# Macaron layer in fp32 on one core: another order for the last two rounds of the first stage, and finer steps on VectorE

## Chip, cores and metric

One core of a Trainium2 chip. The metric is the time of one execution in microseconds (us), as the device counts it; lower is better. Engines: PE (TensorE, matrix products), DVE (VectorE), ACT (ScalarE), POOL (GpSimd), SP (SyncE, which issues the transfers here). All data is fp32.

## What is computed

For x of 4 batches x 2048 tokens x 256 channels, with a layer norm ahead of each part:

```python
def ffn(x):                       # x_prev: the token before, zero for the first
    xr = mu_r * x + (1 - mu_r) * x_prev
    xk = mu_k * x + (1 - mu_k) * x_prev
    return sigmoid(xr @ W_r.T) * (square(relu(xk @ W_k.T)) @ W_v.T)

x = x + 0.5 * ffn(layernorm(x))
q, k, v = heads(layernorm(x) @ qkv_w.T + qkv_b)      # 16 heads of 16 channels
q, k = rotate(q, cos, sin), rotate(k, cos, sin)
x = x + softmax(q @ k.T / 4) @ v @ proj_w.T + proj_b
x = x + 0.5 * ffn(layernorm(x))
```

## The kernel before

**Programs.** Each engine has a program of its own, written out by hand as a Python function (`block.sync`, `gpsimd`, `scalar`, `vector`, `tensor`). An engine runs its instructions strictly in the order written; between engines only semaphores hold (`wait_ge`, `then_inc`). What is written earlier on an engine, and waits, holds everything behind it.

**First stage.** The 8192 tokens are 16 chunks of 512, four per batch. `ffn_steps` runs rounds c = 0 to 16. In round c, PE does FFN 1 of chunk c: `product_k` (L999), the transposes of the next chunk's input (`next_transpose`, L941), `product_r` (through `tokens_by`, L948), and at the end `value` (L948). Between them it does the attention input of chunk c-1: the transposes of its normalised input (`transpose_x2`, L941), `project_qk` (L1024, four units u of 128 rows: 0 and 1 are the queries' halves, 2 and 3 the keys'), `project_v`. DVE does `statistics` (one call for FFN 1 of chunk c+2, another for the attention input of chunk c, with POOL's `inverse_root` giving rstd and nmr behind each, L471 and L474), `mix` (xk and xr from a chunk and its neighbour, L774 to L786, two instructions for each of xk and xr), `rotate` (cosine products out of PSUM, L837; the sine products come from POOL, L484, and are added at L843 and L844), `combine` (L797, L800). A rotated value is kept in two parts, a high one of reduced precision (ACT, `high_halves`, L645) and the rest (DVE, `low_halves`, L850); SP stores both to HBM (`qk_scr`) and loads the heads from there. `rot` holds one chunk: the next `rotate` waits until the low halves are stored (`lo_st`).

**Maxima ahead.** A softmax row needs its maximum before its exponentials, so a head's scores are computed twice: once for the maxima (PE, `max_pair`, L971, two matmuls of 512 keys, then `maximum` on DVE, L808, over 1024 scores), and again in the head. A head has 32 such pairs. From round 8 on each round carries four of them, named A to D here: A behind the first two projection units, B behind units 2 and 3, C in the middle of the value product, D at its end. All use the PSUM banks 0 and 1, which `next_transpose` uses too, so each waits for the maximum before it (`mxd`). `AHEAD_UNITS` (20) and `EARLY_PAIRS` (42) say how many run ahead of the heads: all of head 0, and ten pairs of head 1, which is the first head of batch 1 and needs chunks 4 to 7 stored and loaded.

**The tail.** Round 15 issues the load of batch 1's first head (`first_load(1)`: eight transfers and two of ones); round 16 has only the attention input of chunk 15, behind four pairs of head 1 and the transposed shift of head 0 (`transpose_shift`, L1086: the negated maxima, stored by SP into the head's slot as two more rows of the score product). Then chunk 15's low halves, three pairs, the loads of batch 2.

**Heads.** 64 heads (n), 16 steps each. A step has four score matmuls (L1122), the exponentials on ACT (L713), four value products (L1149) and two pairs of maxima of the next head but the last ones (of the one after it). The shift of the next head is transposed two steps after its last maximum. FFN 2 follows.

## Time and profile before

| | us |
|---|---|
| median of 3 runs (lowest, highest) | 3412.09 (3411.7, 3415.65) |
| the profiled execution | 3410.8 |
| its span in the profile | 3408.4 |

| engine | busy, us | share |
|---|---|---|
| PE | 3340.8 | 98% |
| VectorE | 2928.3 | 86% |
| ScalarE | 2488.7 | 73% |
| GpSimd | 560.4 | 16% |

The profile shows one execution. Its span leaves out 2.4 us around the program. Busy time is an average over stages with different limits, so the first stage (to about 460 us) is read by itself: a timeline row gives start, length, engine, line and operation, and in brackets how long the engine stood idle before it and which instruction released it.

### The profile page before, as it was taken

What the parts mean: (1) busy time and instruction counts of PE and PEld (TensorE: products, weight loads), DVE (VectorE), ACT (ScalarE), POOL (GpSimd) and SP (SyncE); (2) the same over time, 40 slices, a digit from 0 to 9 for tenths busy, and PEclk for the clock granted to TensorE, in tenths of its full rate; (3) what the DMA queues carried; (4) which work ended last, traced back from release to release, by engine and by line L of the source; (5) the groups of instructions that cost most, each with busy time, mean ns of one, the idle gap of its engine ahead of it and who ended that gap; (6) DMA issues with size and microseconds to landing.
All of it is one profiled execution on the core that took longest, in us unless ns stands there. A gap on an engine that the chain in (4) does not pass through costs nothing.

```text
span 3408.4 us, 50295 instructions
## 1 busy us (share of the span) xinstructions
PE 3340.8 (98%) x19008; PEld 1470.8 (43%) x19008; DVE 2928.3 (86%) x3272; ACT 2488.7 (73%) x4825; POOL 560.4 (16%) x601
## 2 busy tenths in 40 slices
PE   7989889999999999999999999999999999999999
PEld 5655533333333333333333333333333333333477
DVE  7878778888888888888888888888888888888587
ACT  4655457777777777777777777777777777777743
POOL 3433311111111111111111111111111111111100
PEclk9999989999999999999999999999999999999999
DMA  5233221111111111111111111111111111110011
GB/s 200 105 113 109 104 90 51 40 41 41 42 42 42 42 42 40 41 42 42 42 42 42 42 42 42 41 40 41 41 40 41 40 40 40 40 40 19 1 50 50
DMA packets 196065, 177.62 MB, mean 52 GB/s; under 512 B 136560, under 2 KB 166512, under 8 KB 183280
## 3 DMA queue, kind: packets, MB, share of 16 engines
q1 hardware_dynamic: 194720, 173.56, 16.0%
q8 instruction: 150, 2.46, 0.3%
q10 hardware_dynamic: 1104, 0.85, 0.1%
q14 instruction: 91, 0.75, 0.1%
HBM read 121.84 MB, written 50.33 MB: 51 GB/s over the span
## 4 chain that ended last, share of the span: by engine, by line
PE 94%; DVE 2%; DMA 1%; issue 1%; ACT 1%; SPq 1%; POOL 0%; DVEq 0%; ACTq 0%
PE ps L1122 33%; PE ps L1149 30%; PE ps L971 15%; PE ps L948 7%; PE ps L1024 3%; PE ps L999 3%; PE ps L1162 2%; PE ps L941 1%; DMA qk_scr<-rot 1%; PE ps L1156 1%; DMA k_slot<-qk_scr 1%; DVE rot L850 1%; DVE bn L746 0%; ACT probs L713 0%; PE ps L1086 0%
## 5 line engine op out<-in xcount | busy, mean ns | idle before, releaser
L808 DVE TENSOR_REDUCE mx<-ps 128x1 f32<-128x1024 f32 x2048 | 2411.7, 1219 | 321.1 <-PE ps L971 319.2
L713 ACT ACTIVATE probs<-ps 128x512 f32<-128x512 f32 x4096 | 2114.2, 606 | 464.1 <-PE ps L1122 458.4
L1122 PE MATMUL ps<-q_slot,k_slot 50*128 50x512 f32 x4096 | 1496.9, 448 | 1.3 <-ACT probs L713 1.3
L971 PE MATMUL ps<-k_slot,q_slot 48*128 48x512 f32 x4096 | 1234.6, 445 | 18.2 <-DVE mx L808 10.1
L1122 PEld LDWEIGHTS ps<-q_slot,k_slot 50*128 50x128 f32 x4096 | 679.6, 185 | 1212.2 <-ACT probs L713 1096.2
L1149 PE MATMUL ps<-probs,vsl 128*32 128x512 f32 x8192 | 1091.9, 605 | 1.0 <-ACT probs L713 0.9
L971 PEld LDWEIGHTS ps<-k_slot,q_slot 48*128 48x128 f32 x4096 | 514.6, 185 | 92.9 <-DVE mx L808 31.3
L514 POOL TENSOR_TENSOR rowsum<-oT,minus_one 128x16 f32<-128x16 f32 x64 | 186.4, 2913 | 796.1 <-DVE oT L897 796.1
L1149 PEld LDWEIGHTS ps<-probs,vsl 128*32 128x32 f32 x8192 | 161.2, 108 | 252.6 <-ACT probs L713 153.2
L531 POOL TENSOR_TENSOR xres<-y_sb,xres 128x256 f32<-128x256 f32 x64 | 47.3, 739 | 763.9 <-ACT y_sb L693 763.9
L592 ACT ACTIVATE relu<-ps 128x512 f32<-128x512 f32 x64 | 38.2, 597 | 152.0 <-PE ps L999 152.0
L506 POOL CAST shift<-negmax 128x16 fp32r<-128x16 f32 x64 | 12.6, 196 | 805.8 <-DVE negmax L815 805.8
L1024 PE MATMUL ps<-x2T,w_qkv 128*128 128x512 f32 x256 | 120.2, 614 | 12.7 <-DVE rot L837 7.6
L999 PE MATMUL ps<-xk,w_k 128*128 128x512 f32 x256 | 118.4, 606 | 5.1 <-DVE xr_even L786 5.1
L471 POOL TENSOR_TENSOR rstd<-veps,minus_half 128x4 f32<-128x4 f32 x48 | 73.1, 1522 | 301.0 <-DVE veps L758 301.0
L948 PE MATMUL ps<-w_v,kact 128*128 128x256 f32 x512 | 118.1, 381 | 2.2 <-ACT kact L599 1.7
L948 PEld LDWEIGHTS ps<-w_v,kact 128*128 128x128 f32 x512 | 96.5, 190 | 17.7 <-ACT kact L599 2.1
L837 DVE SCALAR_TENSOR_TENSOR rot<-ps,b_qk,cos_t 128x512 f32<-128x512 f32 x64 | 48.0, 751 | 64.9 <-ACT qkpre L630 58.7
L484 POOL TENSOR_TENSOR prod<-qkpre,sin_t 128x512 f32<-128x512 f32 x64 | 83.1, 1320 | 124.3 <-ACT qkpre L630 124.3
L630 ACT ACTIVATE qkpre<-ps,b_qk 128x512 f32<-128x512 f32 x64 | 44.0, 687 | 70.0 <-PE ps L1024 70.0
L746 DVE BATCH_NORM_STATS2 bn<-xres 128x6 f32<-128x256 f32 x192 | 67.2, 413 | 25.1 <-issue 24.5
L693 ACT ACTIVATE y_sb<-ps 128x256 f32<-128x256 f32 x64 | 24.6, 384 | 73.9 <-PE ps L1162 73.9
(60 smaller groups left out, 1575.8 us busy)
## 6 DMA issues: line engine op xcount, KB each, us to landing
q_slot<-qk_scr SPq DMA_DIRECT2D x128, 256.0 KB
k_slot<-qk_scr SPq DMA_DIRECT2D x128, 256.0 KB
qk_scr<-high SPq DMA_DIRECT2D x32, 512.0 KB, 4.7
qk_scr<-rot SPq DMA_DIRECT2D x32, 512.0 KB, 3.7
q_slot<-qk_scr SPq DMA_DIRECT2D x128, 128.0 KB
k_slot<-qk_scr SPq DMA_DIRECT2D x128, 128.0 KB
v_scr<-vout SPq DMA_DIRECT2D x16, 512.0 KB, 3.0
out<-xres SPq DMA_DIRECT2D x16, 512.0 KB, 2.9
```

Of the source, the lines that this page charges most:

```text
L471: nc.gpsimd.tensor_tensor(rstd[:, w, :], veps[:, w, :], minus_half[:, :], ALU.pow).then_inc(s_rstd, 1)
L484: last = nc.gpsimd.tensor_tensor(prod[:, a, half, :], qkpre[:, a, 1 - half, :], sin_t[:, span], ALU.mult)
L514: nc.gpsimd.tensor_tensor(rowsum[:, :], oT[:, :, HD], minus_one[:, :], ALU.pow).then_inc(rs_s, 1)
L713: nc.scalar.activation(probs[:, s % 2, j, :], bank(("score", n, s, j)), ACT.Exp, scale=SCALE).then_inc(exps, 1)
L808: nc.vector.tensor_reduce(mx[:, b % 2, pair // 2, pair % 2:pair % 2 + 1], m_ps[:, k:k + 2, :].rearrange("p a n -> p (a n)"), AX.X, ALU.max ...
L948: last = nc.tensor.matmul(to[:, t // 2, (t % 2) * DIM:(t % 2 + 1) * DIM], lhsT[:, ko, t * P:(t + 1) * P], w[:, ko, cols], start=ko == 0, s ...
L971: return nc.tensor.matmul(m_ps[:, kc % 2 if PAIRS * n + u // 2 < EARLY_PAIRS else kc, :], q_slot[n % BATCH][rows, qb * P:(qb + 1) * P].bit ...
L999: last = nc.tensor.matmul(k_ps[:, mo, :], w_k[:, ko, mo * P:(mo + 1) * P], xk[:, par, ko, :], start=ko == 0, stop=ko == KO - 1)
L1024: last = nc.tensor.matmul(k_ps[:, u % 2, :], w_qkv[:, ko, u * P:(u + 1) * P], x2T[:, ko, :], start=ko == 0, stop=ko == KO - 1)
L1122: nc.tensor.matmul(bank(("score", n, s, j)), k_slot[b][rows, s * P:(s + 1) * P].bitcast(F32R), q_slot[b][rows, j * 512:(j + 1) * 512].bitc ...
L1149: last = nc.tensor.matmul(o_ps[VCOLS * j:VCOLS * (j + 1), :], vsl[:, n % BATCH, s, :], probs[:, s % 2, j, :], start=s == 0, stop=s == KB - 1)
L1162: last = nc.tensor.matmul(to, attnT[:, ko, :], w_p[:, ko, :], start=ko == 0, stop=ko == KO - 1)
```

## The change

In all rounds of the first stage:
- `mix` is split. `mix_k` (xk) stays in its place, `mix_r` (xr) comes between the first two cosine products and maximum A. `product_k` waits for xk alone, `product_r` for xr.
- The subtract of the low halves is two instructions of half the size, each stored when done, with a semaphore for queries and one for keys; `rotate` waits for each half on its own.
- Maximum D comes ahead of the statistics that stood before it.

For the last two rounds ACT, DVE and PE have an order written out by hand (`last_steps`, LAST = 15). Chunk 15's attention input gets other homes, its rotated values in `xnT` and its transposed input in `relu`, so that it doesn't wait for chunk 14's. Its high halves are taken by ACT in step 1 of head 0, its low halves by GpSimd, and their stores come behind the loads of batch 2. The load of batch 1's first head is parted in keys, then queries, and the ones later; the values of head 1 are loaded by quarters in rounds 11 to 14; `bias_values(0)` comes in round 14. `AHEAD_UNITS` is 16: 40 pairs run ahead of the heads, 35 of them in banks 0 and 1 and five behind the first three scores of head 0, in four banks. The waits for all stores stand at head 1.

```diff
-AHEAD_UNITS = 20
+AHEAD_UNITS = 16
...
-EARLY_PAIRS = PAIRS + AHEAD_UNITS // 2
+EARLY_PAIRS = PAIRS + 3
+LAST = CHUNKS - 1
...
+        rot_last = xnT[:, :, :, :].rearrange("p a k n -> p (a k n)")[:, 0:4 * CHUNK].rearrange(
+            "p (a f n) -> p a f n", a=2, f=2)
...
             def store_low(c):
-                sp.wait_ge(low_s, c + 1)
                 for a in range(2):
-                    store_part(c, a, 1, rot[:, a, :, :], lo_st)
+                    sp.wait_ge(low_s, 2 * c + 1 + a)
+                    store_part(c, a, 1, rotated(c)[:, a, :, :], lo_st[a])
...
-                if c >= 2:
+                if 2 <= c < CHUNKS:
                     store_low(c - 2)
...
+                if c == LAST:
+                    batch_stored(1)
+                    sp.wait_ge(f1.rps, 2 * LAST)
+                    for half in (0, TILE):
+                        load_keys(0, 1, half)
+                    sp.wait_ge(f1.kps, 2 * CHUNKS)
+                    for half in (0, TILE):
+                        load_queries(0, 1, half)
                 if c == CHUNKS:
-                    store_shift(0, 0)
-                if c >= 1:
+                    store_high(LAST - 1)
+                    store_low(LAST - 1)
+                    store_v(LAST)
+                elif c >= 1:
                     store_v(c - 1)
-                    store_high(c - 1)
+                    if c == LAST:
+                        store_shift(0, 0)
+                    else:
+                        store_high(c - 1)
+                if EARLY_STEP + 3 <= c < LAST:
+                    load_values(1, c - EARLY_STEP - 3, 4)
...
             ffn_steps(step1, 1)
-            store_low(CHUNKS - 1)
-            first_load(2)
-            load_values(1, 0, 1)
+            sp.wait_ge(rot_s, 2 * CHUNKS)
+            batch_stored(2)
+            load_head(0, 2)
+            load_ones(1)
+            store_high(LAST)
+            store_low(LAST)
+            load_ones(2)
...
+
+            def last_low_halves():
+                pool.wait_ge(high_s, 2 * CHUNKS)
+                pool.wait_ge(low_s, 2 * LAST)
...
+                    part = rot_last[:, a, :, :]
+                    nc.gpsimd.tensor_tensor(part.bitcast(F32R), part, high[:, 2 * a:2 * a + 2, :], ALU.subtract).then_inc(low_s, 1)
...
+                if c == LAST - 1:
+                    bias_values(0)
...
-            bias_values(0)
+            last_low_halves()
...
+            def last_steps():
+                relu_k(f1, LAST)
+                square_k(f1, LAST)
+                normalise(LAST - 1, 1, xn2, nmr_a, tps_a, xn_a)
+                ffn_r(f1, LAST, 0)
+                ffn_r(f1, LAST, 1)
+                evacuate_x2T(LAST - 1)
+                evacuate_qk(LAST - 1, 0)
+                normalise(LAST, 1, xn2, nmr_a, tps_a, xn_a)
+                evacuate_v(LAST - 1)
+                evacuate_unit(LAST - 1, 2)
+                evacuate_x2T(LAST)
+                evacuate_unit(LAST - 1, 3)
+                copy_shift(0, t_ps[:, 0, :])
+                evacuate_unit(LAST, 0)
+                high_halves(LAST - 1, 0)
+                evacuate_unit(LAST, 1)
+                high_halves(LAST - 1, 1)
+                evacuate_v(LAST)
+                evacuate_qk(LAST, 1)
+
...
+                    if n == 0 and s == 1:
+                        high_halves(LAST, 0)
+                        high_halves(LAST, 1)
...
+            def mix_r(f, c):
+                par = c % 2
                 dve.wait_ge(f.mixk, c + 1)
                 for ko in range(KO):
                     last = nc.vector.scalar_tensor_tensor(out=xr[par][:, ko, :], in0=xr[par][:, ko, :], scalar=mus[:, 0, ko:ko + 1],
                                                           in1=xnT[:, par, ko, 0:CHUNK], op0=ALU.mult, op1=ALU.add)
                 last.then_inc(f.mix, 1)
...
+                    if c:
+                        dve.wait_ge(lo_st[a], 16 * c)
+                    cosine_product(c, 2 * a)
+                    cosine_product(c, 2 * a + 1)
+                    if a == 0 and has(c + 2):
+                        mix_r(f1, c + 2)
                     early_maximum(c + 1, 1)
...
             def low_halves(c):
-                dve.wait_ge(high_s, 2 * c + 2)
-                whole = rot[:, :, :, :].rearrange("p a f n -> p (a f) n")
-                nc.vector.tensor_tensor(whole.bitcast(F32R), whole, high[:, :, :], ALU.subtract).then_inc(low_s, 1)
+                for a in range(2):
+                    dve.wait_ge(high_s, 2 * c + 1 + a)
+                    part = rot[:, a, :, :]
+                    nc.vector.tensor_tensor(part.bitcast(F32R), part, high[:, 2 * a:2 * a + 2, :], ALU.subtract).then_inc(low_s, 1)
...
-                early_maximum(c, 2 if c == CHUNKS else 0)
                 if has(c - 2):
                     low_halves(c - 2)
                 if has(c + 1):
-                    mix(f1, c + 1)
-                if c == CHUNKS:
-                    early_maximum(c, 2)
+                    mix_k(f1, c + 1)
                 if has(c - 1):
                     rotate(c - 1)
-                if has(c):
-                    combine(f1, c)
-                    dve.wait_ge(f1.out, 2 * c + 2)
-                    statistics(c, 1, bn_a, stats_a, veps_a, nmr_a)
-                    early_maximum(c, 1)
-
-            ffn_steps(step1, 1)
+                elif has(c + 1):
+                    mix_r(f1, c + 1)
+                combine(f1, c)
+                early_maximum(c, 1)
+                dve.wait_ge(f1.out, 2 * c + 2)
+                statistics(c, 1, bn_a, stats_a, veps_a, nmr_a)
+
+            def last_steps():
+                early_maximum(LAST, 1)
+                low_halves(LAST - 2)
+                early_maximum(LAST, 2)
+                combine(f1, LAST)
+                dve.wait_ge(f1.out, 2 * CHUNKS)
+                statistics(LAST, 1, bn_a, stats_a, veps_a, nmr_a)
+                for a in range(2):
+                    dve.wait_ge(lo_st[a], 16 * (LAST - 1))
+                cosine_product(LAST - 1, 0)
+                cosine_product(LAST - 1, 1)
+                early_maximum(LAST, 1)
+                add_sines(LAST - 1, 0)
+                cosine_product(LAST - 1, 2)
+                cosine_product(LAST - 1, 3)
+                early_maximum(CHUNKS, 1)
+                add_sines(LAST - 1, 1)
+                cosine_product(LAST, 0)
+                cosine_product(LAST, 1)
+                early_maximum(CHUNKS, 1)
+                low_halves(LAST - 1)
+                early_maximum(CHUNKS, 1)
+                cosine_product(LAST, 2)
+                cosine_product(LAST, 3)
+                add_sines(LAST, 0)
+                maximum(1, 1, EARLY_PAIRS - PAIRS)
+                add_sines(LAST, 1)
+                for pair in range(EARLY_PAIRS - PAIRS + 1, AHEAD_UNITS // 2):
+                    maximum(1, 1, pair)
+
+            for c in range(LAST):
+                step1(c)
+            last_steps()
...
+                if n == 1:
+                    for a in range(2):
+                        dve.wait_ge(lo_st[a], 16 * CHUNKS)
+                    dve.wait_ge(hi_st, HALF_ST * CHUNKS)
+                    dve.wait_ge(v_st, V_ST * CHUNKS)
...
-                pe.wait_ge(f.mix, c + 1)
+                pe.wait_ge(f.mixk, c + 1)
...
             def product_r(f, c, first_stage):
+                pe.wait_ge(f.mix, c + 1)
...
@@ -1077,17 +1200,43 @@
                     project_qk(c - 1, 1)
                     early_max(c, 1)
                     project_v(c - 1)
-                if has(c):
-                    value(f1, c, True)
+                value(f1, c, True)
                 early_max(c, 1)
+
+            def last_steps():
+                product_k(f1, LAST, True)
+                early_max(LAST, 1)
+                product_r(f1, LAST, True)
+                early_max(LAST, 1)
+                transpose_x2(LAST - 1)
+                early_max(LAST, 1)
+                value(f1, LAST, False)
+                project_qk(LAST - 1, 0)
+                early_max(LAST, 1)
+                project_v(LAST - 1)
+                project_unit(LAST - 1, 2)
+                transpose_x2(LAST)
+                project_unit(LAST - 1, 3)
+                pe.wait_ge(mxd, PAIRS)
+                transpose_shift(0, t_ps[:, 0, :])
+                project_unit(LAST, 0)
+                pe.wait_ge(shiftT_s, 1)
+                early_max(CHUNKS, 1)
+                project_unit(LAST, 1)
+                early_max(CHUNKS, 1)
+                project_v(LAST)
+                project_unit(LAST, 2)
+                early_max(CHUNKS, 1)
+                project_unit(LAST, 3)

...
-            for j in range(QC - 1):
-                score_unit(0, 0, j)
+            max_pair(1, 2 * (EARLY_PAIRS - PAIRS))
+            for u in range(2 * (EARLY_PAIRS - PAIRS) + 2, AHEAD_UNITS, 2):
+                max_pair(1, u)
```

Three places of the order. On VectorE, in a round with maxima, from the low halves on; L850 is the low half, L774 to L781 the first parts of `mix`, L786 xr, L837 the cosine products, L808 a maximum, L843 and L844 the sines. Before:

```order
L850 TENSOR_TENSOR rot<-rot,high 128x2048
L774 COPY xnT<-xnT 128x2
L778 TENSOR_TENSOR xr_even<-xnT 128x1024
L781 SCALAR_TENSOR_TENSOR xk<-xr_even,mus,xnT 128x512 x2
L786 SCALAR_TENSOR_TENSOR xr_even<-xr_even,mus,xnT 128x512 x2
L837 SCALAR_TENSOR_TENSOR rot<-ps,b_qk,cos_t 128x512 x2
L808 TENSOR_REDUCE mx<-ps 128x1
L837 SCALAR_TENSOR_TENSOR rot<-ps,b_qk,cos_t 128x512 x2
L808 TENSOR_REDUCE mx<-ps 128x1
```

After (the same operations at L950, L859 to L866, L874, L921, L900, L928 and L929):

```order
L950 TENSOR_TENSOR rot<-rot,high 128x1024 x2
L859 COPY xnT<-xnT 128x2
L863 TENSOR_TENSOR xr_even<-xnT 128x1024
L866 SCALAR_TENSOR_TENSOR xk<-xr_even,mus,xnT 128x512 x2
L921 SCALAR_TENSOR_TENSOR rot<-ps,b_qk,cos_t 128x512 x2
L874 SCALAR_TENSOR_TENSOR xr_even<-xr_even,mus,xnT 128x512 x2
L900 TENSOR_REDUCE mx<-ps 128x1
L921 SCALAR_TENSOR_TENSOR rot<-ps,b_qk,cos_t 128x512 x2
L900 TENSOR_REDUCE mx<-ps 128x1
```

The low halves are two instructions, and xr stands behind the first two cosine products, ahead of maximum A.

On VectorE at the end of such a round, from maximum C (first row) on, with `combine` and the statistics. Before:

```order
L808 TENSOR_REDUCE mx<-ps 128x1
L797 SCALAR_TENSOR_TENSOR gate<-gate,ps 128x512
L800 SCALAR_TENSOR_TENSOR xres<-gate,xres 128x512
L797 SCALAR_TENSOR_TENSOR gate<-gate,ps 128x512
L800 SCALAR_TENSOR_TENSOR xres<-gate,xres 128x512
L741 MEMSET stand_in 128x1
L746 BN_STATS bn<-xres 128x6 x4
L741 MEMSET stand_in 128x1
L751 BN_AGGR mv<-bn 128x2 x4
L757 TENSOR_SCALAR nmean<-mv 128x4
L758 TENSOR_SCALAR veps<-mv 128x4
L808 TENSOR_REDUCE mx<-ps 128x1
```

After:

```order
L900 TENSOR_REDUCE mx<-ps 128x1
L889 SCALAR_TENSOR_TENSOR gate<-gate,ps 128x512
L892 SCALAR_TENSOR_TENSOR xres<-gate,xres 128x512
L889 SCALAR_TENSOR_TENSOR gate<-gate,ps 128x512
L892 SCALAR_TENSOR_TENSOR xres<-gate,xres 128x512
L900 TENSOR_REDUCE mx<-ps 128x1
L826 MEMSET stand_in 128x1
L831 BN_STATS bn<-xres 128x6 x4
L826 MEMSET stand_in 128x1
L836 BN_AGGR mv<-bn 128x2 x4
L842 TENSOR_SCALAR nmean<-mv 128x4
L843 TENSOR_SCALAR veps<-mv 128x4
```

Maximum D stood behind the statistics of the attention input and now stands ahead of them.

On PE, in the tail; L971 is a pair of maxima, L1086 the shift, L941 the transposes of chunk 15, L1024 its projections, L948 with w_qkv its values, L1122 scores of head 0. Before:

```order
L971 MATMUL ps<-k_slot,q_slot 128x512 x6
L1086 MATMUL ps<-idf,shift 32x128
L971 MATMUL ps<-k_slot,q_slot 128x512 x4
L941 MATMUL ps<-idf,xn 128x128 x8
L1024 MATMUL ps<-x2T,w_qkv 128x512 x4
L971 MATMUL ps<-k_slot,q_slot 128x512 x2
L1024 MATMUL ps<-x2T,w_qkv 128x512 x4
L971 MATMUL ps<-k_slot,q_slot 128x512 x2
L948 MATMUL ps<-w_qkv,x2T 128x256 x8
L971 MATMUL ps<-k_slot,q_slot 128x512 x8
L1122 MATMUL ps<-q_slot,k_slot 128x512 x4
L971 MATMUL ps<-k_slot,q_slot 128x512 x2
```

After (the same at L1099, L1234, L1069, L1152, L1076, L1271), from the shift's transpose on:

```order
L1234 MATMUL ps<-idf,shift 32x128
L1152 MATMUL ps<-relu,w_qkv 128x512 x2
L1099 MATMUL ps<-k_slot,q_slot 128x512 x2
L1152 MATMUL ps<-relu,w_qkv 128x512 x2
L1099 MATMUL ps<-k_slot,q_slot 128x512 x2
L1076 MATMUL ps<-w_qkv,relu 128x256 x8
L1152 MATMUL ps<-relu,w_qkv 128x512 x2
L1099 MATMUL ps<-k_slot,q_slot 128x512 x2
L1152 MATMUL ps<-relu,w_qkv 128x512 x2
L1271 MATMUL ps<-q_slot,k_slot 128x512 x3
L1099 MATMUL ps<-k_slot,q_slot 128x512 x10
L1271 MATMUL ps<-q_slot,k_slot 128x512
```

Chunk 15's transposes and its first unit stand ahead of the first pair of batch 1; three pairs come singly between its projections, and five behind the first scores of head 0.

## Rows read from the trace of the kernel before

**Rows 1.** windows: start:end, length, busy time (count) of each engine, PEclk, DMA share, GB/s

```profile
338.30:365.27 26.97, 25.34 (x98) 15.69 (x96) 23.48 (x48) 15.01 (x26) 9.65 (x8) 1.00 0.27 99
392.28:427.09 34.81, 24.57 (x90) 14.87 (x88) 22.34 (x46) 12.08 (x20) 9.85 (x10) 0.92 0.39 141
427.09:466.56 39.47, 27.45 (x88) 14.01 (x89) 25.30 (x23) 13.88 (x25) 6.40 (x6) 0.68 0.33 117
```

**Rows 2.** waits of PE, 40 to 190 us: total, times, longest

```profile
PE ps L1024 <- DVE rot L837: 1.8, 6, 0.6
```

**Rows 3.** timeline, round 8: start, length, engine, line, operation [idle before <-releaser]

```profile
206.05 3.06 SPq L365 DMA_DIRECT2D qk_scr<-rot  x2
...
215.56 1.41 DVE L837 SCALAR_TENSOR_TENSOR rot<-ps,b_qk,cos_t 128x512 f32<-128x512 f32 x2 [5.94 <-DMA qk_scr<-rot]
...
216.36 5.50 PE L1024 MATMUL ps<-x2T,w_qkv 128*128 128x512 f32 x8 [5.78 <-DVE rot L837]
```

**Rows 4.** timeline, round 12

```profile
341.97 1.22 DVE L808 TENSOR_REDUCE mx<-ps 128x1 f32<-128x1024 f32 x1
...
342.14 1.01 POOL L471 TENSOR_TENSOR rstd<-veps,minus_half 128x4 f32<-128x4 f32 x1 [9.06 <-DVE veps L758]
...
343.28 1.06 PE L941 MATMUL ps<-idf,xn 128*128 128x128 f32 x8 [1.28 <-issue]
...
347.64 1.04 PE L941 MATMUL ps<-idf,xn 128*128 128x128 f32 x8
...
350.22 1.42 DVE L786 SCALAR_TENSOR_TENSOR xr_even<-xr_even,mus,xnT 128x512 f32<-128x512 f32 x2
...
353.49 2.51 POOL L484 TENSOR_TENSOR prod<-qkpre,sin_t 128x512 f32<-128x512 f32 x2 [4.70 <-ACT qkpre L630]
...
354.12 1.21 DVE L808 TENSOR_REDUCE mx<-ps 128x1 f32<-128x1024 f32 x1
...
356.68 0.51 PE L971 MATMUL ps<-k_slot,q_slot 48*128 48x512 f32 x2
...
360.52 0.68 DVE L844 TENSOR_TENSOR rot<-rot,prod 128x512 f32<-128x512 f32 x1
```

**Rows 5.** timeline, a round without maxima, and in FFN 2

```profile
96.97 2.94 POOL L484 TENSOR_TENSOR prod<-qkpre,sin_t 128x512 f32<-128x512 f32 x2 [1.40 <-ACT qkpre L630]
...
97.60 1.20 DVE L843 TENSOR_TENSOR rot<-rot,prod 128x512 f32<-128x512 f32 x1
...
98.72 1.75 DVE L844 TENSOR_TENSOR rot<-rot,prod 128x512 f32<-128x512 f32 x1
...
3231.91 1.90 DVE L786 SCALAR_TENSOR_TENSOR xr_odd<-xr_odd,mus,xnT 128x512 f32<-128x512 f32 x2
```

**Rows 6.** timeline, round 13

```profile
370.20 2.22 POOL L474 TENSOR_TENSOR nmr<-nmean,rstd 128x4 f32<-128x4 f32 x1
...
372.45 2.08 ACT L614 ACTIVATE xn<-xres,nmr,rstd 128x256 f32<-128x256 f32 x4 [0.44 <-POOL nmr L474]
```

**Rows 7.** timeline, the tail of the first stage and head 0

```profile
400.44 0.69 SPq L383 DMA_DIRECT2D q_slot<-qk_scr  x1
...
427.09 0.79 PE L971 MATMUL ps<-k_slot,q_slot 48*128 48x512 f32 x2 [7.75 <-DMA k_slot<-qk_scr]
...
441.89 3.70 PE L1024 MATMUL ps<-x2T,w_qkv 128*128 128x512 f32 x8
...
460.78 1.01 PE L971 MATMUL ps<-k_slot,q_slot 48*128 48x512 f32 x2
...
466.56 1.06 PE L1149 MATMUL ps<-probs,vsl 128*32 128x512 f32 x8
```

**Rows 8.** windows: the step of head 62 that holds no maxima

```profile
3176.28:3178.89 2.61, 2.16 (x13) 0.63 (x13) 1.70 (x3) 2.07 (x6) 0.73 (x3) 1.00 0.00 0
```

**Rows 9.** timeline, a head of stage 2

```profile
710.83 1.32 SPq L399 DMA_DIRECT2D q_slot<-shiftT  x2
...
718.59 0.62 PE L1122 MATMUL ps<-q_slot,k_slot 50*128 50x512 f32 x2
```

More of the change, by code:

```diff
@@ L273, in macaron @@
         high_s, low_s = sem("high_s"), sem("low_s")
-        hi_st, lo_st, v_st = sem("hi_st"), sem("lo_st"), sem("v_st")
+        hi_st, v_st = sem("hi_st"), sem("v_st")
+        lo_st = [sem(f"lo_st{a}") for a in range(2)]
         HALF_ST, V_ST = 2 * 16, 16
@@ L788, in mix @@
                 last.then_inc(f.mix, 1)
+            def mix(f, c):
+                mix_k(f, c)
+                mix_r(f, c)
             def combine(f, c):
@@ L1058, in step1 @@
             def step1(c):
[L1059 to L1070 removed]
+                product_k(f1, c, True)
+                next_transpose(f1, c + 1)
+                product_r(f1, c, True)
                 if has(c - 1):
@@ L1087, in transpose_shift @@
                                     idf[:, :]).then_inc(cps, 1)
-            ffn_steps(step1, 1)
-            early_max(CHUNKS, 3)
+            for c in range(LAST):
+                step1(c)
+            last_steps()
             def bank_free(turn):
```

175 lines of the change are left out of this document (91 added, 84 removed).

## Prediction

> **What bounds the kernel now.** I read the page's first part, then a table of busy time by stage, then the waits of TensorE (PE) in each stage and the timeline around each wait. PE is busy in nearly all of the span (the table above), so a change outside PE's own work can only remove or add gaps of PE. In a round with maxima PE is busy 25.34 of 26.97 us and VectorE 23.48 [rows 1]: two engines with little to spare. The tail of the first stage is another matter: in the 34.81 us from the last FFN 1 product PE works 24.57, in the next 39.47 us 27.45, at a granted clock of 0.68 [rows 1]. There PE waits for transfers and for VectorE. The heads and FFN 2 hold no such gaps, and the change hardly touches them. So four stretches are priced: rounds 2 to 7, round 8, rounds 9 to 14, and the tail up to the second step of head 0. The profiled execution took 3410.8 us (span 3408.4), 1.3 below the median of 3412.1; the sum is made against 3410.8 and 1.3 is added at the end.
>
> **Rounds 2 to 7.** PE waits for the cosine products six times, 1.8 us in all [rows 2], since the last part of `mix` stands ahead of them on VectorE. Split off, `mix_r` runs behind them, so the waits go. What would be late next are the second cosine pair and the sines; they wait for ScalarE and GpSimd, and the 0.2 to 0.3 us a round is covered there. Term **-1.5** (0 to -1.8).
>
> **Round 8.** SP's store of low halves (3.06 us to issue two transfers) stands behind head 0's load; VectorE waits 5.94 us for it and PE 5.78 [rows 3]. With two subtracts and a semaphore for each half, the first cosine pair waits for the first transfer alone, so it starts by about half of the 3.06, or 1.5, earlier; the load ahead stays. Term **-1.5** (0, if the two land together, to -3.1).
>
> **Rounds 9 to 13, what is gained.** Ahead of `next_transpose` PE stands 1.28 us, since it needs the bank that the maximum at 341.97 reads [rows 4]. With that maximum ahead of the statistics the gap closes. But the statistics come 1.2 us later, and through rstd, nmr and normalisation they lead to the x2 transposes (347.64). Six of these 1.28 us gaps stand in rounds 9 to 14. Walking the chain: the statistics, done at 341.97, now end near 343.2; rstd takes 1.01 and nmr some 0.2 [rows 4], the four normalisations 2.08 [rows 6], and some 0.3 lie between the engines, so PE transposes at about 346.8: 0.85 earlier, not 1.28. That is -0.85 a round.
>
> **Rounds 9 to 13, what is lost.** `mix_r` costs 1.42 (350.22) and used to run ahead of the projections; now it stands between the first cosine pair and maximum A. GpSimd begins its sine products right then (353.49, two in 2.51) [rows 4]. How a VectorE instruction with two SBUF inputs fares beside that is seen elsewhere: the sine additions that ran under GpSimd's products took 1.20 and 1.75 [rows 5], against 0.68 alone (360.52) [rows 4]; and this very instruction pair took 1.90 instead of 1.42 in FFN 2, where GpSimd adds an output tile at that moment [rows 5]. Bounds for `mix_r` are thus 1.42 and 1.42 + 1.6 = 3.0. I take 3.0, since row 97.60 is the same partner, of the same length, in the same position. Maximum A then ends at 354.12 + 1.21 + 3.0 - 0.85 = 357.5, and PE, which wants the banks for pair B at 356.68 - 0.85 = 355.8, waits 1.65. Net 0.80 a round, five rounds: **+4.0**. Without the stretch maximum A ends at 355.9, the wait is 0.1 and the rounds give -0.75 x 5 = -3.7. That is the widest pair of bounds in this sum. Behind the waiting PE stand projection v and the value products; VectorE has 3.5 us of the round to spare [rows 1], so the wait isn't paid twice. Two row facts keep it from being worse: the cosine products beside GpSimd aren't stretched, and the second sine product no longer meets the sine additions, which gives VectorE about 0.6 back.
>
> The Trainium skill, "SBUF — State Buffer", section "Who interferes with whom", says that VectorE instructions with two SBUF inputs and GpSimd instructions that read SBUF exclude one another for a whole instruction, and that issue order decides which one blocks. The trace agrees (1.75 against 0.68). By it alone each half of `mix_r` would wait for a whole sine product, and the price would be some 0.2 us a round above mine, +5 in place of +4.0, as an estimate. The same rule speaks against the new place of `mix_r`.
>
> **Round 14.** There are no statistics of a later chunk here that part the low-half subtract from rstd and nmr, which now run beside it. Such a meeting is seen at 370.20, where nmr took 2.22 and ScalarE waited 0.44 for it [rows 6]. The x2 transposes come 0.3 later (up to 1.6), and pair B waits 1.65 as above: **+1.9** (+0.3 to +3.2).
>
> **The tail.** Before: the first load of batch 1's head is issued at 400.44, PE gets its first pair at 427.09 after 7.75 us of waiting, 26.65 after the issue; the second value product of head 0 starts at 466.56, 39.47 after that [rows 7]. After: chunk 15's products are done while the load is under way. The loads are issued some 0.4 us later in the round (the maximum and the shorter stores ahead of them) and are the same eight transfers; I take 26.65 again, since nothing shows them faster (bound: 5 us less, for PE can't use them sooner). For in the new order PE does about 28 us of matmuls at full clock (by the columns: 3.7 each for `product_k`, `product_r`, `value`, the two projection pairs and v of chunk 14, 1.85 for one unit of chunk 15, 1.06 for each of two groups of transposes, and four pairs), from the last FFN 1 product to the first pair of batch 1, arrives some 5 us ahead of the load, and waits. From the release the path is: that pair, 0.79, at half clock; projections 1, 2 and 3 of chunk 15 at 3.70/2 each (441.89) = 5.55, projection v with as many columns as two units 3.7, two pairs of 0.51 [rows 4] 1.0; 1.8 more while the clock is low, by the same eight matmuls that took 5.50 after a 5.78 us wait [rows 3] and 3.70 otherwise [rows 7]: 12.8 together. Then VectorE's chain: the cosine product 0.7 (1.41 for two, [rows 3]) and as much for ScalarE's evacuation ahead of it, two sine additions under GpSimd 2.95 [rows 5], two free ones of 0.68 [rows 4] 1.36, four maxima of 1.21, together 10.6 (rounded up). Then head 0's first two steps as before, 460.78 to 466.56, 5.8 [rows 7]. Sum 29.2 against 39.47: -10.3; with the 0.4 of later issue **-9.9** (-7.5, if PE's wait lasts longer and the slow clock lies on the projections longer; -14.9, if the load came while PE still works). What was cut: four pairs that alternated with VectorE, a low half and its stores on the path, and chunk 15's projections behind the load.
>
> What covers the moved parts: the low halves on GpSimd and the high halves in step 1 lie under head 0's scores, and their stores, which SP issues behind batch 2's loads, are first needed by head 3. `bias_values(0)` in round 14 lies in GpSimd's idle time. If it met `mix_r` or a low half, the price is its one operation, within round 14's bound.
>
> **The end.** `AHEAD_UNITS` 16 for 20 moves two pairs of a head from one step to another. The step without maxima in head 62 takes 2.61 like the others [rows 8], so they cost no PE time in the heads. The shift is transposed one step later. In head 62 and in head 1, whose shift store comes behind two queued loads, this may wait a little: **+0.7** (0 to +3).
>
> **The sum.** -1.5 - 1.5 + 4.0 + 1.9 - 9.9 + 0.7 = -6.3. From 3410.8 that is 3404.5, and with the 1.3 up to the median 3405.8. Own range, with the smaller bounds: 3400 to 3412.
>
> **Rivals.**
> 1. `mix_r` isn't stretched, since GpSimd loses the meeting instead. For it: the lock could fall to whichever is first, and VectorE is nearly as early. Against: rows 5 show VectorE losing three times. The rounds then give -3.7 and round 14 +0.4: the sum is -15.5, 3397. Chance 0.12.
> 2. The tail gives less: the load lands as late as before and the half clock then covers all of projections, v and pairs. For it: the granted clock of 0.68 over 39 us [rows 1]. The 12.8 becomes 0.8 + 10.25 x 1.5 (5.50 to 3.70) = 16.2 and VectorE's chain stays; -6.5 in place of -9.9, 3409. With it belongs a load that lands 2 us later through the larger v loads beside it: 3411. Chance 0.16.
> 3. Slower: the shift store of every head. It is now one step, 2.61, later. Today SP issues it at 710.83 for a score at 718.59 [rows 9], 7.76 us ahead, of which 1.32 go into the issue; 6.4 are left for the landing, and 3.8 after the change. If it takes longer, each of some 60 heads waits; with 0.3 us each that is 18 us against a gain of 6.3: 3424. For it: the landing has no row of its own, and value loads share the queue. Against: the store is small, and today no head waits. It decides from 0.1 us a head. Chance 0.08.
> 4. The change does not do what it says: PE's gap before `next_transpose` stays, since the release there is the transposes' normalised input, not the maximum. The rounds then give +1.65 x 5 = +8.2 in place of +4.0: 3410. Chance 0.08.
>
> **How the numbers follow.** 0.56 for the forecast, and 0.12, 0.16, 0.08, 0.08 for the rivals. 0.2% is 6.8 us, about what a measurement of this kernel can tell from no change; the bound is 3405.3, just below the forecast. Of the forecast's 0.56 some 0.28 lie below it; with rival 1 faster has 0.40. The rest of the forecast and rivals 2 and 4 give 0.52 for no change, rival 3 gives 0.08 for slower. The range is from rival 1's 3397, less 2 for the tail's larger bound, to 3413, above rival 2.
>
> **What would show it.** Right: no 1.28 us gap before the next chunk's transposes in rounds 9 to 14, x2 transposes 0.85 earlier, `mix_r` near 3.0 in rounds 9 to 13, PE waiting about 1.65 for maximum A ahead of pair B, rounds of 27.8 us; PE 5 us idle before the first pair of batch 1, and 29 us from there to the second value product. Wrong: `mix_r` at 1.42, a release of PE in the tail that is not a load, a wait for the shift in the heads.

## The result and the profile after

| | before | after |
|---|---|---|
| median, us (lowest, highest; 8 runs each) | 3413.70 (3410.51, 3417.11) | 3405.01 (3401.56, 3408.54) |
| span of the profiled execution | 3408.4 | 3399.7 |

The ratio is 0.9975, 95% interval 0.9966 to 0.9984: 8.7 us less. Forecast were 3405.8, a change of -6.3. The difference lies just beyond the 0.2% that counted as no change (the interval reaches from 0.16% to 0.34%). The forecast gave no change 0.52, and faster 0.40. One execution of a later kernel, the one with the low halves in one instruction, ran at a granted clock of 0.885 and took 3548.93; its ratio leaves that execution out.

The stages of the profiled executions, from the start of one FFN 1 product (`product_k`) to the next, and then by the value products of the heads (us; "again" is the changed kernel unedited, from the first experiment):

| stage | before | after | again | difference (after) | forecast |
|---|---|---|---|---|---|
| start to the end of round 1 | 56.01 | 53.79 | 53.39 | -2.2 | none |
| rounds 2 to 7 | 141.33 | 139.04 | 139.03 | -2.3 | -1.5 |
| round 8 | 33.05 | 31.02 | 31.13 | -2.0 | -1.5 |
| rounds 9 to 13 | 134.88 | 138.00 | 137.94 | +3.1 | +4.0 |
| round 14 | 27.01 | 28.54 | 28.53 | +1.5 | +1.9 |
| tail, to head 0's third step | 76.89 | 66.20 | 65.38 | -10.7 | -9.9 |
| from there to step 13 of head 2 | 115.50 | 116.58 | 115.80 | +1.1 | in +0.7 |
| from there to the last value product | 2636.96 | 2639.75 | 2637.73 | +2.8 | in +0.7 |

The windows of the changed kernel that answer to [rows 1] (start:end, length, busy time of PE, PEld, DVE, ACT, POOL with counts, PEclk, DMA share, GB/s): a round with maxima, the tail to PE's release, and from there to head 0's second value product.

```profile
306.65:334.25 27.60, 25.45 (x98) 15.72 (x96) 24.07 (x49) 15.03 (x26) 8.84 (x8) 1.00 0.28 97
390.39:424.20 33.81, 28.75 (x104) 17.81 (x103) 20.73 (x45) 14.82 (x27) 10.78 (x11) 0.95 0.36 129
424.20:452.76 28.56, 22.59 (x71) 10.46 (x72) 23.35 (x23) 10.99 (x18) 9.06 (x6) 0.70 0.30 105
```

A round has grown from 26.97 to 27.60 while PE's work stayed the same. In the tail 4.2 us more of PE's work lies ahead of the release (28.75 against 24.57). Behind it PE is busy 22.59 us in place of 27.45 and stands idle 5.97 in place of 12.02. The timeline of that round with maxima (round 12) shows both halves of its story, as [rows 4] did:

```profile
310.19 1.04 PE L1069 MATMUL ps<-idf,xn 128*128 128x128 f32 x8
...
314.96 1.09 PE L1069 MATMUL ps<-idf,xn 128*128 128x128 f32 x8 [0.28 <-ACT xn L670]
...
320.88 2.95 POOL L524 TENSOR_TENSOR prod<-qkpre,sin_t 128x512 f32<-128x512 f32 x2 [5.11 <-ACT qkpre L687]
321.50 2.87 DVE L874 SCALAR_TENSOR_TENSOR xr_odd<-xr_odd,mus,xnT 128x512 f32<-128x512 f32 x2
...
324.30 1.21 DVE L900 TENSOR_REDUCE mx<-ps 128x1 f32<-128x1024 f32 x1
...
325.65 0.50 PE L1099 MATMUL ps<-k_slot,q_slot 48*128 48x512 f32 x2 [1.52 <-DVE mx L900]
```

PE's gap of 1.28 ahead of `next_transpose` (310.19) is gone, and the x2 transposes (314.96) wait 0.28 for their normalised input: they now start 8.31 after the round's first product, against 9.34 before (347.64 - 338.30). Then xr takes 2.87 beside GpSimd's products, which take 2.95 themselves, maximum A is late, and pair B waits 1.52.

The rows of the tail, to [rows 7], and of head 1:

```profile
399.13 0.69 SPq L400 DMA_DIRECT2D k_slot<-qk_scr  x1
...
424.20 0.49 PE L1099 MATMUL ps<-k_slot,q_slot 48*128 48x512 f32 x2 [3.52 <-issue]
...
452.76 1.93 PE L1298 MATMUL ps<-probs,vsl 128*32 128x512 f32 x8
...
456.59 1.06 PE L1298 MATMUL ps<-probs,vsl 128*32 128x512 f32 x8
...
527.62 1.34 SPq L419 DMA_DIRECT2D q_slot<-shiftT  x2
...
534.17 0.50 PE L1271 MATMUL ps<-q_slot,k_slot 50*128 50x512 f32 x2 [1.00 <-issue]
```

PE is released 25.07 after the first issue and has waited 3.52; head 0's second value product comes 28.56 after that, but still takes 1.93, at half clock, so the third step comes 1.2 late (not so in the second profile of this kernel, where the step took 2.61 as later ones do). At 534.17 stands a wait that the kernel before did not have: head 2's scores, 6.55 after SP issued the shift that they need.

Between the release and the second value product PE ends its projections at 436.32 and then waits for VectorE, 0.91 for a cosine product and 3.19, 1.54 and 0.34 for maxima. The longest of these:

```profile
441.81 0.80 PE L1099 MATMUL ps<-k_slot,q_slot 48*128 48x512 f32 x2 [3.19 <-DVE mx L900]
```

### The profile page after: what moved, and what is told of

Read it like the earlier page. It is cut to its first block, busy times and chain, and to the rows that moved or that the text cites. A ratio compares the mean times of both kernels' runs of the same rounds, so it can differ in the third digit from the quotient of the medians.

```text
span 3399.7 us, 50344 instructions
## 1 busy us (share of the span) xinstructions
PE 3342.8 (98%) x19008; PEld 1471.6 (43%) x19008; DVE 2936.2 (86%) x3286; ACT 2487.9 (73%) x4825; POOL 556.3 (16%) x603
## 4 chain that ended last, share of the span: by engine, by line
PE 94%; DVE 2%; issue 1%; ACT 1%; POOL 0%; DMA 0%; SPq 0%; ACTq 0%; POOLq 0%; DVEq 0%
PE ps L1271 32%; PE ps L1298 30%; PE ps L1099 16%; PE ps L1076 7%; PE ps L1152 3%; PE ps L1127 2%; PE ps L1311 2%; PE ps L1069 1%; PE ps L1305 1%; DVE mx L900 1%; ACT probs L798 0%; PE ps L1234 0%; DVE gate L889 0%; ACT xn L670 0%; DVE bn L831 0%
## 5 line engine op out<-in xcount | busy, mean ns | idle before, releaser
L900 DVE TENSOR_REDUCE mx<-ps 128x1 f32<-128x1024 f32 x2048 | 2411.4, 1218 | 330.4 <-PE ps L1099 328.0
L1271 PE MATMUL ps<-q_slot,k_slot 50*128 50x512 f32 x4096 | 1497.7, 448 | 2.8 <-issue 1.0
L1099 PE MATMUL ps<-k_slot,q_slot 48*128 48x512 f32 x4096 | 1234.0, 445 | 18.6 <-DVE mx L900 14.2
L1271 PEld LDWEIGHTS ps<-q_slot,k_slot 50*128 50x128 f32 x4096 | 679.3, 185 | 1216.1 <-ACT probs L798 1095.5
L1099 PEld LDWEIGHTS ps<-k_slot,q_slot 48*128 48x128 f32 x4096 | 516.3, 185 | 92.6 <-issue 33.2
L1076 PE MATMUL ps<-w_v,kact 128*128 128x256 f32 x512 | 119.5, 385 | 2.7 <-ACT kact L655 1.7
L1152 PE MATMUL ps<-x2T,w_qkv 128*128 128x512 f32 x240 | 111.7, 610 | 8.6 <-ACT x2T L681 4.8
L512 POOL TENSOR_TENSOR rstd<-veps,minus_half 128x4 f32<-128x4 f32 x48 | 61.2, 1276 | 311.8 <-DVE veps L843 311.8
L1076 PEld LDWEIGHTS ps<-w_v,kact 128*128 128x128 f32 x512 | 97.7, 192 | 18.7 <-issue 2.5
L921 DVE SCALAR_TENSOR_TENSOR rot<-ps,b_qk,cos_t 128x512 f32<-128x512 f32 x60 | 43.5, 744 | 39.1 <-ACT qkpre L687 33.7
```

What stands on the lines that cost most here:

```text
L900: nc.vector.tensor_reduce(mx[:, b % 2, pair // 2, pair % 2:pair % 2 + 1], m_ps[:, k:k + 2, :].rearrange("p a n -> p (a n)"), AX.X, ALU.max ...
L1076: last = nc.tensor.matmul(to[:, t // 2, (t % 2) * DIM:(t % 2 + 1) * DIM], lhsT[:, ko, t * P:(t + 1) * P], w[:, ko, cols], start=ko == 0, s ...
L1099: return nc.tensor.matmul(m_ps[:, kc % 2 if PAIRS * n + u // 2 < EARLY_PAIRS else kc, :], q_slot[n % BATCH][rows, qb * P:(qb + 1) * P].bit ...
L1152: last = nc.tensor.matmul(k_ps[:, u % 2, :], w_qkv[:, ko, u * P:(u + 1) * P], transposed_x2(c)[:, ko, :], start=ko == 0, stop=ko == KO - 1)
L1271: nc.tensor.matmul(bank(("score", n, s, j)), k_slot[b][rows, s * P:(s + 1) * P].bitcast(F32R), q_slot[b][rows, j * 512:(j + 1) * 512].bitc ...
```

## Experiments

Each edit is made to the changed kernel. The theory at the outset: the tail gave the gain; rounds 9 to 14 lost because xr stands beside GpSimd's sine products and ahead of maximum A.

**Again, unedited.**

> The changed kernel once more, without an edit. In its first profile a head took 43.36 us against 43.33 before, in all 59 heads from head 2 to head 60, 1.9 us in sum, with no wait of PE that explains it. If that belongs to the change, it appears again here, within 0.01 us a head. If it belongs to the execution, this profile shows a head of another length, such as 43.33, and the time moves by about 2 us.

Measured: median 3408.08 of 11 runs (3397.78 to 3411.58), ratio to before 0.9979 [0.9970, 0.9987]. From head 2 to the end of the heads it took 2637.73, 2.0 less than the first profile: the longer heads belong to that execution, not to the change. What stays of it is 0.8, around head 62. The spread of 14 us, wider than that of the kernel before, stayed open here.

**Xr behind maximum A; xr between the first two cosines; xr with xk again.**

```diff
-                    if a == 0 and has(c + 2):
-                        mix_r(f1, c + 2)
                     early_maximum(c + 1, 1)
+                    if a == 0 and has(c + 2):
+                        mix_r(f1, c + 2)
```

> One edit: xr is mixed behind maximum A, not ahead of it. Theory: in rounds 9 to 13 the two xr instructions took 2.87 us in place of 1.42, since GpSimd's sine products run beside them, and so maximum A, and PE's pair B behind it, came 1.52 us late. Behind maximum A they hold back nothing that PE needs soon: no wait ahead of pair B, a round of about 26.1 us in place of 27.60 (before the change 26.97), round 14 about 27.0 in place of 28.54, and a time some 9 us lower, near 3396. Rival: the rounds are longer because the statistics now stand behind maximum D, so that the x2 transposes are late; then they stay near 27.6 and the time near 3405. Second rival: xr delays the second cosine pair and maximum B, and PE waits ahead of pair C in place of pair B: a round near 27, 3402.

```diff
                     cosine_product(c, 2 * a)
+                    if a == 0 and has(c + 2):
+                        mix_r(f1, c + 2)
                     cosine_product(c, 2 * a + 1)
-                    if a == 0 and has(c + 2):
-                        mix_r(f1, c + 2)
```

> One edit: xr is mixed between the first and the second cosine product, where GpSimd has not yet begun its sine products. Theory: most of the two instructions then runs alone, near 1.5 us in place of 2.87, maximum A ends before PE wants pair B (by some 0.5 us), a round is 26.1 to 26.4 us and the time 3396 to 3398. Rival: what counts is that 1.42 us of work stand ahead of maximum A at all, stretched or not; then pair B still waits some 0.1 to 1.5 us and the round stays over 26.9. In rounds 2 to 7 the second cosine comes late, so up to 0.3 us a round of PE's old wait for it may return (2 us).

```diff
                     mix_k(f1, c + 1)
+                    mix_r(f1, c + 1)
...
-                elif has(c + 1):
-                    mix_r(f1, c + 1)
...
-                    if a == 0 and has(c + 2):
-                        mix_r(f1, c + 2)
```

> The split of mix is undone: xr directly behind xk, ahead of the cosine products, as before the change; product_r still waits for xr and product_k for xk alone. Theory: rounds 9 to 13 fall to about 26.1 us, since maximum D stays ahead of the statistics and pair B does not wait (7.5 us), round 14 by 1.5, and rounds 2 to 7 get their waits for the cosine products back (2.3 us). The start-up, where PE's first product came 1.75 us earlier and round 0 was 0.47 shorter, keeps its gain, since that product waits for xk alone. Sum -6.7, near 3398. Rival: the rounds of maxima owe their length to the statistics' place; then only losses remain, near 3407.

**The sine products wait for xr**, so that VectorE keeps the changed order:

```diff
                 pool.wait_ge(qev, 4 * c + 2 + 2 * a)
+                if a == 0 and has(c + 2):
+                    pool.wait_ge(f1.mix, c + 3)
```

> One edit: GpSimd's first sine product of a chunk waits until xr is mixed; VectorE's order is that of the changed kernel. Theory: it is GpSimd's work at the same time, not xr's place, that makes the two instructions 2.87 us long; they take 1.42, pair B waits 0.1 us or not at all, rounds 9 to 13 fall from 27.6 to about 26.2 us; the sine products end some 1.2 us later, which the sine additions behind maximum B hide. The time falls to 3398 to 3401, if the stretch behind the tail gives back what it gave back with xr behind maximum A. Rival: xr is slow at this place for another reason, such as the PSUM traffic or the cosine products: 2.9 us and rounds of 27.6.

| | after | behind A | between | with xk | sines wait |
|---|---|---|---|---|---|
| median, us | 3405.01 | 3398.13 | 3400.03 | 3399.79 | 3399.14 |
| ratio to before | 0.9975 | 0.9952 | 0.9960 | 0.9960 | 0.9959 |
| xr, two instructions | 2.87 | 1.96 | 1.41 | 1.42 | 1.41 |
| rounds 2 to 7 | 139.04 | 139.03 | 140.63 | 140.86 | 141.30 |
| rounds 9 to 13 | 138.00 | 130.00 | 130.00 | 131.14 | 130.60 |
| round 14 | 28.54 | 26.96 | 26.96 | 26.96 | 27.08 |
| head 0's third step to step 13 of head 2 | 116.58 | 123.09 | 121.27 | 117.43 | 120.14 |

The last kernel is the sharpest, since nothing on VectorE moved. Its round 12:

```profile
321.26 1.41 DVE L876 SCALAR_TENSOR_TENSOR xr_odd<-xr_odd,mus,xnT 128x512 f32<-128x512 f32 x2
322.59 1.22 DVE L902 TENSOR_REDUCE mx<-ps 128x1 f32<-128x1024 f32 x1
322.80 3.74 POOL L526 TENSOR_TENSOR prod<-qkpre,sin_t 128x512 f32<-128x512 f32 x3 [7.27 <-issue]
323.72 0.74 DVE L923 SCALAR_TENSOR_TENSOR rot<-ps,b_qk,cos_t 128x512 f32<-128x512 f32 x1
323.95 0.49 PE L1101 MATMUL ps<-k_slot,q_slot 48*128 48x512 f32 x2
```

In the same place, without GpSimd beside it, xr takes 1.41, and pair B (323.95) waits for nothing. So it is GpSimd's work at the same time that cost the rounds 7.4 us (8.0 with xr elsewhere), and the rival of the late statistics falls: they stand behind maximum D in all four kernels, and the rounds are 26.0 to 26.2. The cosine and the maximum beside GpSimd keep their 0.74 and 1.22. With xr ahead of the second cosine, with xk, or with the sines held, rounds 2 to 7 lost 1.6 to 2.3. How much of the gain reaches the whole time is less clear: the medians fell by 5 to 7 against the first measurement of the changed kernel (3405.01), by 8 to 10 against the second (3408.08). In the single profiled executions the stretch from head 0 to head 2 took 0.9 to 6.5 more than in the first profile; the last experiments below look at that.

**Maximum D behind the statistics again.**

```diff
-                early_maximum(c, 1)
                 dve.wait_ge(f1.out, 2 * c + 2)
                 statistics(c, 1, bn_a, stats_a, veps_a, nmr_a)
+                early_maximum(c, 1)
```

> One edit: maximum D stands behind the statistics again, all else as changed. Theory: PE's 1.28 us gap ahead of next_transpose comes back in rounds 9 to 14, the x2 transposes come some 0.85 us later, so a round is 28.4 us in place of 27.6, and the time is some 4 to 5 us higher, near 3409.5. Rival: the move gained nothing, since the statistics it delays are what the x2 transposes wait for; then rounds stay at 27.6 and the time at 3405.

Measured: 3409.03 (0.9993 [0.9984, 1.0002]); rounds 9 to 13 142.87, 28.57 each, with the gap of 1.28 back. The move is worth 1.0 us a round, 4.9 in these five.

**Low halves in one instruction.**

```diff
-                for a in range(2):
-                    dve.wait_ge(high_s, 2 * c + 1 + a)
-                    part = rot[:, a, :, :]
...
+                dve.wait_ge(high_s, 2 * c + 2)
+                whole = rot[:, :, :, :].rearrange("p a f n -> p (a f) n")
+                nc.vector.tensor_tensor(whole.bitcast(F32R), whole, high[:, :, :], ALU.subtract).then_inc(low_s, 2)
```

> One edit: the low halves of a chunk are subtracted by one instruction again, and both stores are issued behind it; each half keeps its own semaphore. Theory: of the 2.0 us that round 8 became shorter, the part that came from an earlier first subtract (1.1 us) is lost, the part from the semaphore for each half stays; elsewhere nothing changes: +1, near 3406. Rival: all of it came from the semaphores: 0, 3405. A third: the one instruction meets GpSimd's rstd once instead of twice and the x2 transposes of later rounds come earlier: -1.

Measured: 3409.28 (0.9992 [0.9983, 1.0001]). Round 8 lost 1.1, as expected (32.18). Round 14 lost 3.0 (31.51), which no theory had:

```profile
368.53 2.28 DVE L949 TENSOR_TENSOR rot<-rot,high 128x2048 fp32r<-128x2048 f32 x1
368.70 2.98 POOL L512 TENSOR_TENSOR rstd<-veps,minus_half 128x4 f32<-128x4 f32 x1 [11.66 <-DVE veps L843]
...
374.38 1.09 PE L1068 MATMUL ps<-idf,xn 128*128 128x128 f32 x8 [2.50 <-ACT xn L670]
```

Here GpSimd is the one that waits: rstd, which takes 1.01 alone, stands out the whole subtract, and PE waits 2.50 for the x2 transposes. With the subtract in halves rstd took 1.91 and PE waited 1.23. The other 1.7 us are the clock: the eight matmuls behind that wait took 5.36 at a granted 0.68, against 3.67 at 1.00 in the rounds before.

**AHEAD_UNITS 20 again**

```diff
-AHEAD_UNITS = 16
+AHEAD_UNITS = 20
```

> One edit: AHEAD_UNITS 20 again, so 42 pairs run ahead of the heads (35 still in the old banks) and the shift is transposed one step earlier in each head. Theory: the tail gets two more maxima of VectorE, 2.4 us; heads 1 and 62 lose their new waits (about 1.0 and 0.9 us), and if the slower heads (43.36 us against 43.33) belong to the moved pairs, the heads get 1.9 us back: between -1.4 and +0.5, 3403.6 to 3405.5. Rival: the two pairs hide under other work in the tail, as PE and VectorE wait there: -4, 3401.

Measured: 3402.65 (0.9971 [0.9961, 0.9982]), 3400.11 to 3404.28. The tail is 3.2 longer (69.40), and no wait for the shift is left in heads 1 to 3 or in head 62. Head 2's scores start 7.75 after SP issued their shift, as in the kernel before (7.76). The interval overlaps that of the changed kernel, so which is faster stays open.

**Unit 1 of chunk 15 ahead of the first pair of batch 1.**

```diff
                 project_unit(LAST, 0)
+                project_unit(LAST, 1)
                 pe.wait_ge(shiftT_s, 1)
                 early_max(CHUNKS, 1)
-                project_unit(LAST, 1)
```

> One edit: PE projects unit 1 of chunk 15 ahead of the first pair of batch 1, not behind it. Theory: in the tail PE is held by the load (3.5 us idle, released 25.1 us after the first issue), so 1.85 us of work moves into idle time; PE stands idle only some 1.7 us, its granted clock then stays high, as it did after a wait of 2.15 us before the change, and the projections run at full clock: 3 to 4 us less, near 3401.5. Rival: VectorE's chain behind the release (sines, cosines, low halves, maxima) sets the end of the tail, and what PE does earlier is only waited for later: 0 to -1, 3404 to 3405.

Measured: 3405.11 (0.9978 [0.9968, 0.9988]). PE waited 2.29 in place of 3.52, but the tail did not shorten (67.44). This does not decide between the theory and the rival, since PE was not earlier behind the release:

```profile
426.80 0.79 PE L1099 MATMUL ps<-k_slot,q_slot 48*128 48x512 f32 x2 [1.32 <-DVE mx L900]
427.53 6.17 PE L1076 MATMUL ps<-w_qkv,relu 128*128 128x256 f32 x16
```

The second pair now stands directly behind the first and waits 1.32 for its maximum, and projection v takes 6.17 in place of 4.06. The last projection ends 12.8 after the release, against 12.1 in the changed kernel. That VectorE ends the tail is read from PE's waits above; no run here tests it.

**The shift's store ahead of the load** in head 1, alone, with xr behind maximum A, and in heads 1 and 2 with it. In the kernel with xr behind A SP's timeline has, in head 1,

```profile
518.10 1.34 SPq L419 DMA_DIRECT2D q_slot<-shiftT  x2
```

and PE's, at head 2's first scores,

```profile
526.38 0.80 PE L1271 MATMUL ps<-q_slot,k_slot 50*128 50x512 f32 x2 [2.74 <-issue]
```

and its windows from there (columns as above):

```profile
526.38:540.00 13.62, 13.62 (x57) 5.83 (x61) 7.47 (x7) 6.98 (x14) 4.23 (x3) 0.51 0.16 50
540.00:560.00 20.00, 20.00 (x122) 7.89 (x126) 16.95 (x16) 15.49 (x32) 0.74 (x1) 1.00 0.11 46
```

PE is released 8.28 after the shift's issue, having waited 2.74. It runs the next 13.62 us at a granted 0.51, half of full speed, and loses more by that than by the wait. In heads that don't wait the scores start 5.15 after the shift's issue; in the kernel before it was 7.76 [rows 9], as the shift was transposed one step earlier.

```diff
+                if n == 1:
+                    store_shift(n + 1, (b + 1) % BATCH)
                 if 1 <= n <= HEADCOUNT - BATCH:
...
                     load_head(h + (b + 3) // BATCH, (b + 3) % BATCH)
-                if n + 1 < HEADCOUNT:
+                if n != 1 and n + 1 < HEADCOUNT:
                     store_shift(n + 1, (b + 1) % BATCH)
```

> One edit: in head 1, SP stores the shift of head 2 ahead of the load of the fourth batch-0 slot's next head, not behind its eight transfers. Theory: PE's wait ahead of head 2's scores (1.00 us in the first profile of the changed kernel, 0.2 in the second, over 2 in other versions), is for that store, which lands 6.5 to 8.3 us after its issue behind the queued load; it falls to 0 and the time by 0.2 to 1 us, within noise, near 3404 to 3407. Rival: the wait is for the head's own load; then it stays between 0.2 and 2.7.

> Two edits: xr is mixed behind maximum A, and in head 1 the shift's store comes ahead of the load. Theory: the 7.9 us that rounds 9 to 13 gain stay, and the 7.3 us that the stretch from head 0 to head 2 gave back (123.09 in place of 115.8) go with the wait of 2.74 and the low clock behind it: span near 3387 to 3388, time near 3391. Rival: the stretch is bound by the loads of batches 2 and 3 themselves, which start behind chunk 15's rotation; then another wait takes the place and the time stays near 3398.

> As the version with xr behind maximum A and the shift's store ahead of the load in head 1, with that order in head 2 too. In that version a wait of 0.83 us stood ahead of head 3's scores, where the next shift's store came behind a load that SP took 18 us to issue. Theory: the queue of loads that began in the tail moves one head on with each exchange and has drained by head 3; no wait is left there, the granted clock stays high, and the time falls by 0.5 to 1.5, near 3390. Rival: the load of head 2's slot now comes too late for its maxima, and PE waits for it at the end of head 2 or in head 3: 3392 to 3400.

| | alone | with xr behind A | in heads 1 and 2, with xr behind A |
|---|---|---|---|
| median, us (lowest, highest) | 3401.62 (3400.71, 3406.05) | 3391.28 (3391.12, 3392.14) | 3393.03 (3391.36, 3399.23) |
| ratio to before | 0.9969 [0.9957, 0.9981] | 0.9939 [0.9927, 0.9952] | 0.9947 [0.9932, 0.9961] |
| head 0's third step to step 13 of head 2 | 115.61 | 115.63 | 115.58 |
| wait ahead of head 3's scores | 1.94 | 0.83 | none |

Ahead of head 2 the wait is gone in all three. In the first two it has moved one head on, to the shift behind the next load; in the profile of the first kernel that cost 5.2 us (2644.97 from there to the end of the heads, against 2639.75 in the changed kernel's first profile, whose other heads were as long). The third removed that too, but 0.66 now stands ahead of head 4's, so the queue had not drained by head 3, and there is no gain: its interval overlaps that of the second. The second is the fastest measured: 0.61% below the kernel before.

## Why the prediction was right, and where not

- **What bounds.** Right: PE's idle time fell from 67.6 to 56.9 us, while its busy time rose by 2.0; FFN 2 is unchanged within 0.1 us. That the whole came within 2.4 us of the forecast is partly luck: a gain at the start that it left out (-2.2) and a loss in the heads that it had too small (+3.9 for +0.7, 2.0 of it the longer heads of that one execution) nearly cancel.
- **Start.** Missed. The prediction began with round 2. The first FFN 1 product waited for all of `mix` of chunk 0; now it waits for xk alone, and PE's wait there fell from 5.1 to 3.7. It starts 1.75 earlier, in every version here 1.4 to 1.8. A wait that the diff touches has to be followed to every place where it is met, here the very first chunk.
- **Rounds 2 to 7.** Right in kind, too small: -2.3. The listed waits were 1.8; the rest has no cause shown. With xr back ahead of the cosines 1.8 of it goes.
- **Round 8.** -2.0 for -1.5. Undoing the halves gave 1.1 back; PE still waits 3.85 there.
- **Rounds 9 to 13.** The mechanism held: the gap closed, xr took 2.87 (3.0 forecast), pair B waited 1.52 (1.65). The net was +0.63 a round for +0.80; the wait less the x2 transposes, which came 1.03 earlier and not 0.85, gives 0.49, so 0.14 has no cause shown. Rival 1, no stretch, is refuted, rival 4 also. By the sentence on the Trainium skill ("SBUF — State Buffer", "Who interferes with whom") alone the five rounds would have cost +5, by the prediction's estimate; measured +3.1. Its direction agrees: 2.87 with GpSimd's reads beside it, 1.41 without. Its full length doesn't: xr and the two sine products lie together within 3.49 us (320.88 to 324.37), less than the 1.41 and 2.51 that they take apart.
- **Round 14.** +1.5 for +1.9. The x2 transposes came 9.27 after the round's first product (9.35 before) and not 0.3 later; pair B's wait of 1.52 is the term. Its excess over the other rounds was small because the halves let rstd through between them, as the run with one subtract shows.
- **Tail.** -10.7 for -9.9; the forecast ended at head 0's second value product, and to there it is -11.9, of which the low clock, one step longer than assumed, takes back 1.2. Release 25.07 after the issue for 26.65, with PE idle 5.06 ahead of it in all (5 forecast), 3.52 of that right before the pair; from there to the second value product 28.56 for 29.2, 12.1 of it to the last projection (12.8 forecast) and 16.4 behind it (10.6 and 5.8). Rival 2, a smaller gain, did not come. No run takes the order of the tail apart, so this largest term rests on the two traces.
- **The end.** The place was named, head 1's shift behind the queued loads, but its price was wrong. It was put at a wait of up to 3 us with head 62, as if a wait cost its own length. A wait of 1.0 cost that; waits of 1.94 to 2.74 cost 3.3 to 7.6, by the half clock that follows. What exposed the store is `AHEAD_UNITS` 16: with 20 the scores come one step later behind it and wait for nothing. Why the store lands 5.8 us after its issue in one execution and 8.3 in another stays open. The shortening of the stages before does not set it: the unedited kernel waited 1.00 and 0.24, and the kernel with the low halves in one instruction, whose first stage is longer, 2.00. Whether this wait makes the changed kernel's spread of 7 and 14 us is not shown either: with the store moved and xr behind A five runs lie within 1.0 us, but with it moved in two heads within 7.9.
- **Rival 3,** a wait in every head, did not come: in the changed kernel only heads 2 and 63 wait for theirs.

## To carry to other kernels

Before a VectorE instruction with two inputs in SBUF is moved, look at what GpSimd runs at the new place; here the price was a doubling (2.87 for 1.41), and if a maximum or another short step that frees a bank stands behind, PE pays it. A wait of 2 us is not 2 us: look whether the granted clock falls behind it. And when a small store is issued a step later than before, look for the place where most loads are queued ahead of it: here that was in head 1, outside the stage that was changed, and head 2 paid.

## What the runs showed of the hardware

PE's wait ahead of head 2's scores, the granted clock of the 13.62 us behind it, in which PE was busy throughout, and what the stretch around it (head 0's third step to step 13 of head 2) took beyond the 115.5 that it takes without a wait:

| kernel | wait, us | granted clock | beyond 115.5, us |
|---|---|---|---|
| changed kernel, second profile | 0.24 | 1.00 | 0.3 |
| changed kernel, first profile; D behind the statistics; xr with xk | 1.00; 1.04; 1.04 | 1.00 | 1.1; 1.1; 1.1 |
| low halves in one instruction; unit 1 first; sines wait | 2.00; 2.26; 2.30 | 0.87 | 3.3; 3.7; 3.8 |
| xr between the cosines | 2.26 | 0.62 | 5.8 |
| xr behind A | 2.74 | 0.51 | 7.6 |

Where the low clock of the tail still reached into the stretch (its first step took 3.30 to 3.42 in place of 2.61) that part, 0.7 to 0.8, is taken off. Two waits of the same 2.26 thus cost 3.7 and 5.8. A wait of 2.15 in the tail of the kernel before (ahead of the transposes at 401.59) left the granted clock at 1.00 up to 415. Behind the wait of 2.74 the granted clock was 0.51 for 13.6 us, then 1.00.

A store of two small pieces (the shift, 2 x 16 x 128 values each) held PE until 5.78 to 8.28 us after its issue where eight loads had been queued ahead of it, and not at all, with the scores 5.15 us after the issue, where they were queued behind.

A GpSimd instruction of 128x4 (rstd) took 1.01 alone, 1.91 beside VectorE's subtract in halves and 2.98 beside the subtract in one.
